# The row chain of nodes and sources in one pass of small steps on four PSUM banks

**Profiler page.** One profiled execution on the slowest core, in us unless ns is written; L12 is line 12 of the kernel. 1 busy time (PEld: TensorE's weight loads), 2 busy tenths in 40 slices (PEclk: granted clock), 3 DMA queues, 4 the chain that ended last, 5 costly groups with the idle time before them and its releaser, 6 DMA issues. The chain is left out here.

```text
span 4437.5 us, 54781 instructions
## 1 busy us (share of the span) xinstructions
PE 2908.7 (66%) x13218; PEld 2095.1 (47%) x13218; DVE 2588.8 (58%) x7447; ACT 1853.7 (42%) x4985; POOL 2531.6 (57%) x2608
## 2 busy tenths in 40 slices
PE   3555547888888888856566547875453333994695
PEld 2333324666666666634333324553443332984453
DVE  5555545666666666657666656885444664005884
ACT  0000005555555555536555553332443554331485
POOL 5777753444444444414355547885776875772376
PEclk9777777888887888868777768897666565675555
DMA  3444432222222222226545554332554554551342
GB/s 98 111 113 108 114 93 70 84 85 85 83 84 81 83 86 83 84 68 185 148 113 156 159 149 117 107 109 79 154 162 128 158 150 123 156 162 40 114 150 76
DMA packets 748530, 500.12 MB, mean 113 GB/s; under 512 B 52376, under 2 KB 705665, under 8 KB 748228
## 3 DMA queue, kind: packets, MB, share of 16 engines
q1 hardware_dynamic: 689926, 435.12, 33.8%
q0 software_dynamic: 51200, 49.58, 4.9%
q10 hardware_dynamic: 7200, 13.14, 1.0%
HBM read 330.24 MB, written 210.09 MB: 122 GB/s over the span
## 5 line engine op out<-in xcount | busy, mean ns | idle before, releaser
L1141 POOL TENSOR_TENSOR dense_u<-dense_x,c_b_p 125x1024 f32<-125x1024 f32 x100 | 235.0, 2350 | 695.5 <-DMA dense_x<-in_x 695.5
L1234 PE MATMUL dense_psO<-row_out,dense_x1T 128*125 128x130 f32 x1600 | 377.9, 324 | 16.2 <-DVE dense_out L1345 12.2
L1996 PE MATMUL conv_psA<-c_L_gnn_W,conv_agg 128*128 128x128 f32 x800 | 186.9, 428 | 301.9 <-DVE conv_agg L2044 301.9
L1235 PE MATMUL dense_psO<-hidden_out,dense_hT 128*125 128x130 f32 x1600 | 363.9, 315 | 0.0
L1234 PEld LDWEIGHTS dense_psO<-row_out,dense_x1T 128*125 128x125 f32 x1600 | 308.8, 233 | 99.7 <-issue 97.2
L366 DVE TENSOR_SCALAR h_hot_w<-h_row_nof,h_partsf 128x1024 bf16<-128x1024 int16 x400 | 175.4, 492 | 256.8 <-PE h_ps L412 256.4
L1996 PEld LDWEIGHTS conv_psA<-c_L_gnn_W,conv_agg 128*128 128x128 f32 x800 | 173.6, 329 | 315.7 <-DVE conv_agg L2044 315.7
L1372 POOL DMA_INDIRECT found<-node_table,src_ix x200 | 289.7, 1449 | 53.5 <-issue 46.8
L2443 POOL DMA_INDIRECT out<-b_out,out_ix x200 | 199.4, 997 | 184.3 <-ACT b_out L2432 124.0
L1235 PEld LDWEIGHTS dense_psO<-hidden_out,dense_hT 128*125 128x125 f32 x1600 | 296.8, 230 | 0.0
L557 POOL DMA_INDIRECT l_src<-d,found x200 | 248.1, 1241 | 70.5 <-issue 54.9
(11 more groups left out here) (376 smaller groups left out, 8108.4 us busy)
## 6 DMA issues: line engine op xcount, KB each, us to landing
dense_x<-in_x SPq DMA_DIRECT2D x100, 500.0 KB
out<-dense_out SPq DMA_DIRECT2D x100, 500.0 KB
s<-chain_s_x SPq DMA_DIRECT2D x75, 512.0 KB, 4.5
b_x<-d SPq DMA_DIRECT2D x100, 256.0 KB, 3.0
h_dst<-in_dst_ext ACTq DMA_DIRECT2D x50, 256.5 KB
s<-h_rows SPq DMA_DIRECT2D x50, 256.0 KB
d<-h_rows SPq DMA_DIRECT2D x50, 256.0 KB
b_src<-s SPq DMA_DIRECT2D x50, 256.0 KB
```

Of the source, the lines that this page charges most:

```text
L1141: pool.tensor_tensor(self.u[:, b], self.x[:, b], self.k.c["b_p"][0:self.P, 0:D].unsqueeze(1).to_broadcast([self.P, UT, D]), ALU.add).then_ ...
L1234: pe.matmul(self.tile(b, t), self.x1T[:, b, h, at:at + P], self.k.row_out[:], start=(t == lo), stop=False, skip_group_check=True)
L1235: last = pe.matmul(self.tile(b, t), self.hT[:, b, h, at:at + P], self.k.hidden_out[:], start=False, stop=(t == hi - 1), skip_group_check=True)
L1996: last = pe.matmul(psA[j][:, at], agg[:, j, at], c[weight][:], start=True, stop=True, skip_group_check=True)
```

**Starting point.**

| what | value |
|---|---|
| median time | 4414.64 us |
| the profiled execution's own time | 4439.24 us |
| its span in the trace | 4437.5 us |
| PE busy, share of the span | 2908.7 us, 66% |
| VectorE (DVE) busy | 2588.8 us, 58% |
| ScalarE (ACT) busy | 1853.7 us, 42% |
| GpSimd (POOL) busy | 2531.6 us, 57% |
| mean granted TensorE clock | 0.741 of full speed |
| DMA | 500.12 MB, mean 113 GB/s |

**Computes.**

```python
x = ln(x + L0(x))   # relu(agg @ Wp.T + bp + h); attention sum over the edges of a node
x = ln(x + L1(x))   # m = relu([h_src, h_dst] @ W_edge + b_edge); neigh = segment_sum(m, dst)
                    # relu(((1 + eps) * h + neigh) @ W1 + b1) @ W2 + b2
x = ln(x + L2(x))   # twice: h = relu((segment_sum(h[src] * out_norm * e_weight) * in_norm) @ W + b) + h
x = ln(x + L3(x))   # elu(sum over edges of softmax(scores) * (x @ kernel)[src] + bias)
```

**Patch.**

- `dense_pass` and `chain_pass` go, and `rows_pass` comes in their place: one pass over 125 units, of which the first 25 are the sources' (128 rows a tile) and the others the nodes' (125 rows a tile). A unit's work is cut into steps of 10 parts to a unit, and each engine's program takes the steps in the order of the parts. It uses four PSUM banks. The output product is copied to SBUF with its two extra columns, the square is taken from there, the scaled copy is made by ScalarE in place, and the mixing product goes to a PSUM bank of its own and is added by VectorE.
- The 200 gathers of found places move from the nodes' pass to `attention0_sum`, where GpSimd issues eight in each turn. What they feed, the edges' scale, is computed at its end, and takes in the targets' norm.
- `attention0_sum` computes its variances on VectorE and writes zeros for all but the first slot of a target.
- `edge_mlp` uses four banks and takes the normalised row from a sum of squares and a root, with weights whose mean has been taken out; before, it used statistics, moments and a power on GpSimd.
- The convolutions put the bias into PSUM with a product, leave out the scaling by the targets' norm, and take the root on ScalarE instead of GpSimd. These stages are written out in full instead of looped.
- `softmax3` uses two PSUM banks instead of four.

```diff
         prepare_weights(k)
         dense_constants(k)
         graph_and_scores(k)
-        dense_pass(k)
         softmax0(k)
+        k.rows = ChainRows(k, lasting, ctx)
+        rows_pass(k)
         attention0_sum(k)
-        chain_pass(k, "chain_s", D, k.tiles, k.s[0], None)
         edge_mlp(k)
         convolution(k, "conv1", k.s[2], k.d[2], None, "L2_gnn_W1", "b_conv1", k.dh)
         convolution(k, "conv2", k.sh, k.dh, k.d[2], "L2_gnn_W2", "b_conv2", k.d[3])
-        attention3_terms(k)
-        softmax3(k)
...
+class ChainRows:
...
+    PARTS = 10
+    GROUPS = ((0, 3), (3, 6), (6, 8))
+    AHEAD = 14
+    LENGTH = 32
...
+        self.x, self.z = sb("x", [D, 2, UT, D]), sb("z", [D, 2, UT, D + 2])
+        self.t, self.x1, self.square, self.x2, self.h1 = (sb(n, [D, UT, D]) for n in ("t", "x1", "square", "x2", "h1"))
+        self.x1T, self.hT = sb("x1T", [D, 2, CH]), sb("hT", [D, 2, CH])
+        self.stats = sb("stats", [D, UT, 6])
...
+        self.psT = [ctx.enter_context(k.nc.psum_tensor(f"rows_psT{h}", [D, CH], F32)) for h in (0, 1)]
+        self.psZ = [ctx.enter_context(k.nc.psum_tensor(f"rows_psZ{n}", [D, CH], F32)) for n in (0, 1)]
...
+    def unit(self, n, offset):
+
+        u, rest = divmod(n - offset, self.PARTS)
+        return u if rest == 0 and 0 <= u < self.units else None
+
...
+    def gpsimd(self, pool, count):
+        s, k = self.s, self.k
+        for n in self.span("gpsimd", count):
+            u = self.unit(n, 0)
+            if u is not None:
+                P = self.height(u)
+                pool.wait_ge(s["loaded"][u % 2], 16 * (u // 2 + 1))
+                if u > 0:
+                    pool.wait_ge(s["x1_ready"], u)
+                pool.tensor_tensor(self.t[0:P], self.x[0:P, u % 2], k.c["b_p"][0:P, 0:D].unsqueeze(1).to_broadcast([P, UT, D]),
+                                   ALU.add).then_inc(s["bias_added"], 1)
...
+    def vector(self, dve, count):
...
+                    dve.tensor_scalar(self.mixer[0:P, b, :, 0], m["r2"][0:P, b], 1.0, None, ALU.mult).then_inc(s["rr_ready"], 1)
+                    dve.memset(self.mixer[0:P, b, :, 1], 0.0)
+                    dve.scalar_tensor_tensor(m["gain"][0:P, b], m["r2"][0:P, b], 2.0, m["rz"][0:P, b], ALU.mult, ALU.mult).then_inc(s["gain_ready"], 1)
+                else:
+                    dve.wait_ge(s["sd3_ready"], self.dense_before(u) + 1)
+                    dve.reciprocal(self.mixer[0:P, b, :, 1], m["sd3"][0:P, b]).then_inc(s["r3_ready"], 1)
+                    dve.wait_ge(s["r3_ready"], self.dense_before(u) + 1)
+                    dve.tensor_tensor(self.mixer[0:P, b, :, 0], m["r2"][0:P, b], self.mixer[0:P, b, :, 1], ALU.mult).then_inc(s["rr_ready"], 1)
+                    dve.wait_ge(s["rr_ready"], u + 1)
+                    dve.scalar_tensor_tensor(m["gain"][0:P, b], self.mixer[0:P, b, :, 0], 2.0, m["rz"][0:P, b], ALU.mult, ALU.mult).then_inc(s["gain_ready"], 1)
+            u = self.unit(n, 1)
+            if u is not None:
+                P = self.height(u)
+                dve.wait_ge(s["bias_added"], u + 1)
+                dve.scalar_tensor_tensor(self.t[0:P], self.t[0:P], 0.0, self.x[0:P, u % 2], ALU.max, ALU.add).then_inc(s["t_ready"], 1)
+                dve.wait_ge(s["t_ready"], u + 1)
+                for t in range(UT):
+                    last = dve.bn_stats(self.stats[0:P, t], self.t[0:P, t])
+                last.then_inc(s["stats_ready"], 1)
...
+            u = self.unit(n, 14)
+            if u is not None:
+                P = self.height(u)
+                dve.wait_ge(s["square_ready"], u + 1)
+                dve.tensor_reduce(m["size"][0:P, u % 2], self.square[0:P], mybir.AxisListType.X, ALU.add).then_inc(s["size_ready"], 1)
+            for g, (lo, hi) in enumerate(self.GROUPS):
+                u = self.unit(n, 24 + g)
+                if u is not None:
+                    P, b = self.height(u), u % 2
+                    dve.wait_ge(s["scaled_ready"], u + 1)
+                    dve.wait_ge(s["rest_ready"], 3 * u + g + 1)
+                    dve.tensor_tensor(self.z[0:P, b, lo:hi, 0:D], self.z[0:P, b, lo:hi, 0:D], self.group((g + 1) % 2, g, D, P), ALU.add).then_inc(s["out_ready"], 1)
...
+            u = self.unit(n, 17)
+            if u is not None and self.is_source(u):
...
+                    dve.wait_ge(s["h1_ready"], before)
...
+    def scalar(self, act, count):
+        s, m, k = self.s, self.small, self.k
+        for n in self.span("scalar", count):
+            for g, (lo, hi) in enumerate(self.GROUPS):
+                u = self.unit(n, 11 + g)
+                if u is not None:
+                    P, b = self.height(u), u % 2
+                    if u > 1 and g == 0:
+                        act.wait_ge(s["stored_out"][b], 16 * (u // 2))
+                    act.wait_ge(s["z_ready"], 3 * u + g + 1)
+                    act.activation(self.z[0:P, b, lo:hi], self.group(g % 2, g, D + 2, P), ACT.Copy).then_inc(s["z_kept"], 1)
+            u = self.unit(n, 13)
+            if u is not None:
+                P = self.height(u)
+                act.wait_ge(s["z_kept"], 3 * u + 3)
+                if u > 0:
+                    act.wait_ge(s["size_ready"], u)
+                act.activation(self.square[0:P], self.z[0:P, u % 2, :, 0:D], ACT.Square).then_inc(s["square_ready"], 1)
+            u = self.unit(n, 15)
+            if u is not None:
+                P = self.height(u)
+                act.wait_ge(s["size_ready"], u + 1)
+                act.activation(m["sdz"][0:P, u % 2], m["size"][0:P, u % 2], ACT.Sqrt, bias=k.eps_ln[0:P, 0:1], scale=1.0 / D).then_inc(s["sdz_ready"], 1)
...
+            u = self.unit(n, 5)
+            if u is not None:
+                P, b = self.height(u), u % 2
+                if u > 0:
+                    act.wait_ge(s["x1T_ready"], 2 * u)
+                    if self.is_source(u - 1):
+                        act.wait_ge(s["stored_x1"], 16 * self.sources_before(u))
+                if self.is_source(u):
+                    act.wait_ge(s["shift_ready"], self.sources_before(u) + 1)
+                    for t in range(UT):
+                        last = act.activation(self.x1[0:P, t], self.t[0:P, t], ACT.Identity, bias=m["shift"][0:P, b, t:t + 1], scale=m["r1"][0:P, b, t:t + 1])
+                else:
+                    act.wait_ge(s["r1_ready"], u + 1)
+                    for t in range(UT):
+                        last = act.activation(self.x1[0:P, t], self.t[0:P, t], ACT.Copy, scale=m["r1"][0:P, b, t:t + 1])
+                last.then_inc(s["x1_ready"], 1)
...
+            u = self.unit(n, 7)
+            if u is not None:
+                half = UT // 2 * self.height(u)
+                for h in (0, 1):
+                    act.wait_ge(s["x1T_ready"], 2 * u + h + 1)
+                    if u > 0:
+                        act.wait_ge(s["z_ready"], 3 * u)
+                    act.activation(self.x1T[:, h, 0:half], self.psT[h][:, 0:half], ACT.Identity, bias=k.second_bias[:, 0:1]).then_inc(s["x1T_kept"], 1)
+            u = self.unit(n, 9)
+            if u is not None:
+                half = UT // 2 * self.height(u)
+                for h in (0, 1):
+                    act.wait_ge(s["hidden_ready"], 2 * u + h + 1)
+                    act.activation(self.hT[:, h, 0:half], self.psT[h][:, 0:half], ACT.Relu, bias=k.first_bias[:, 0:1]).then_inc(s["hT_ready"], 1)
+            u = self.unit(n, 21)
+            if u is not None:
+                P, b = self.height(u), u % 2
+                act.wait_ge(s["gain_ready"], u + 1)
+                if self.is_source(u):
+                    act.wait_ge(s["x2_ready"], self.sources_before(u) + 1)
+                for t in range(UT):
+                    last = act.activation(self.z[0:P, b, t, 0:D], self.z[0:P, b, t, 0:D], ACT.Copy, scale=m["gain"][0:P, b, t:t + 1])
+                last.then_inc(s["scaled_ready"], 1)
+
...
+            for g, (lo, hi) in enumerate(self.GROUPS):
+                u = self.unit(n, 10 + g)
+                if u is not None:
+                    P = self.height(u)
+                    pe.wait_ge(s["hT_ready"], 2 * u + 2)
+                    if g == 2:
+                        pe.wait_ge(s["z_kept"], 3 * u + 1)
+                    elif u > 1:
+                        pe.wait_ge(s["out_ready"], 3 * (u - 2) + (2 if g == 0 else 3))
+                    for t in range(lo, hi):
+                        h, at = t // (UT // 2), (t % (UT // 2)) * P
+                        tile = self.psZ[g % 2][0:P, (t - lo) * (D + 2):(t - lo + 1) * (D + 2)]
+                        pe.matmul(tile, self.x1T[:, h, at:at + P], k.row_out[:], start=(t == lo), stop=False, skip_group_check=True)
+                        last = pe.matmul(tile, self.hT[:, h, at:at + P], k.hidden_out[:], start=False, stop=(t == hi - 1), skip_group_check=True)
+                    last.then_inc(s["z_ready"], 1)
+            for g, (lo, hi) in enumerate(self.GROUPS):
+                u = self.unit(n, 23 + g)
```

(89 more changed lines are left out.)

1266 lines of the change are left out of this document (403 added, 863 removed).

**Outcome.** The kernel now needs 9.8% more time.

The changed kernel took 4841.91 us (median of four runs, 4836.88 to 4853.39), the kernel before 4411.59 us over the same comparison. The ratio is 1.098, with a 95% interval of 1.094 to 1.102: slower by almost a tenth. The forecast was 4650 us with an upper bound of 4790; the direction was right, the size was not.

A forecast was written before the change was run, and what follows sets the result against it. The nodes' pass was taken as bound by TensorE and ScalarE leaning on each other, the new unit by ScalarE's program order. 4415 + 308 + 100 - 75 - 85 - 10 = 4653; predicted 4650 us, between 4420 and 4790.

The forecast's parts named there:

- The pass as an in-order chain: New rows pass: ScalarE gets a second scaling, about 10.5 us a unit in all, and every wait lies in its program order.
- seven pieces of a unit: New pass's unit: 2.3 transposes/copies, 2.3 hidden products/ReLUs, 2.3 output/copy, 2.43 second scaling, 1.9 copies/square, 2.3 roots/sum, 2.43 first scaling.
- The unit's length: New rows pass: pieces come near 16 us a unit, taken as 15.5 for some overlap; 125 units cost 1938 us.
- The base of the subtraction: Nodes' pass and sources' stage before: taken as 1240 + 430 us, giving +308 for the new pass.
- filling and draining: New rows pass: 40 us to fill and drain, besides the 125 units.
- The first sum: Takes over 200 gathers; GpSimd, with the bias, needs about 335 us where it took 235: +100.
- The edge network: Loses the normalisation in parts from VectorE, busy 312 of 402 us: -75.
- The second convolution: Loses GpSimd's root (287 of 380 us) and falls to its gathers: -85.
- Smaller things: Remaining small changes, not itemised: -10 us.

**Why the prediction was right in its direction and wrong in its size.**

**Main cause.** The kernel became slower because the new pass over the rows costs 2132 us where the two stages it replaces took 1740. Its unit takes 16.83 us, and that is a single chain through ScalarE's and TensorE's program order. With the new pass alone put into the kernel before, the kernel took 4820 us (the kernel before 4421 in that comparison); the changed kernel took 4842, the kernel before 4412. Moving three roots to later places in ScalarE's program, with the same instructions and banks, took the unit to 15.60 us and the kernel to 4700 us. Eight banks instead of four, in the same order, left it at 4856 us. So the order of ScalarE's program is shown to be worth 154 of the 392 us. How the other 238 divide is open: ScalarE's second scaling (2.43 us a unit) and the clock have a part, and no run took the scaling out or gave eight banks an order of their own.

**The pass as an in-order chain: right.** The prediction said that every wait would lie in ScalarE's own program order, and listed seven pieces of a unit. The trace shows these pieces end to end, 16.71 us in the unit read, with ScalarE busy for 10.54 of them, where 10.5 was forecast. Of the nodes' pass before, the prediction has ScalarE busy for 7.1 us a unit; the window gives 7.0 (703.10 us for 100 units), and 7.8 for VectorE. The sum uses neither. The prediction also said that eight banks let one unit's output products run beside the next one's transposes; by themselves they do not, as eight banks in the new order gained nothing.

**The unit's length: the step that failed first.** The forecast added the seven pieces up to near 16 and took 15.5 "as some of it overlaps". That discount of 0.5 us had no ground: on this chain no piece overlaps another. Three pieces (first output product and copy; copies and square; root, sum of squares and root) were 0.8 us too long in sum: 2.13, 1.74 and 1.84 us instead of 2.3, 1.9 and 2.3. Two were too short: transposes and copies 2.70 instead of 2.3, hidden products and ReLUs 3.53 instead of 2.3. The last is the mis-sized term. A hidden product of 500 columns took 1.25 us on average in the nodes' pass before (249.4 us for 200, two instructions each) and 1.71 in the new pass (427.9 for 250):

```profile
L1217 PE MATMUL dense_psT<-dense_x1T,hidden_in 128*128 128x500 f32 x400 | 249.4, 710 | 50.8 <-ACT dense_x1T L1211 50.2
L1024 PE MATMUL rows_psT<-rows_x1T,hidden_in 128*128 128x500 f32 (+1 forms) x500 | 427.9, 1005 | 1.6 <-ACT rows_x1T L952 1.6
```

It now comes in a stretch of low clock. The windows of the changed kernel, with the granted clock third from the end:

```profile
2002.00:2004.00 2.00, 1.24 (x4) 0.65 (x4) 0.00 (x0) 1.97 (x5) 0.00 (x0) 1.00 0.05 18
2004.00:2007.00 3.00, 0.98 (x3) 0.29 (x2) 2.32 (x5) 1.64 (x7) 0.00 (x0) 0.93 0.00 0
2007.00:2013.50 6.50, 5.29 (x12) 2.71 (x12) 5.31 (x14) 3.68 (x9) 2.36 (x1) 0.51 0.25 74
2013.50:2018.70 5.20, 4.09 (x34) 3.71 (x33) 2.18 (x12) 3.25 (x10) 0.00 (x0) 1.00 0.30 107
```

After 5 us in which TensorE did 2.2 us of work, the clock stands at half (1.2 of 2.4 GHz) through the transposes and the hidden products. The Trainium skill says on its page "TensorE: Matmul & The Clock Gate" (section "HAM oscillation — how this bites in real kernels") that a product loop that waits for its data between short bursts starts each burst at the low clock. This trace agrees in pattern, with 0.51 in the stretch after the waits, though the longest single wait of TensorE in the unit is 1.8 us. In a run with six extra products a unit behind the last mixing product the high clock came back earlier, and the hidden products took 278.7 us in all instead of 427.9, 2.23 us a unit instead of 3.42. These 1.19 us are nearly the whole of the 1.23 by which the term was too small, so its miss is the low clock. That kernel was no faster (4885 us), as the extra products held up the transposes. With eight extra products a unit put into TensorE's waits the time fell by only 49 us, and the low stretch stayed in the unit read. The estimate had been read off a unit of the kernel before in which a hidden product ran at a granted clock of 1.00 and took 1.10 us:

```profile
1202.93 1.10 PE L1217 MATMUL dense_psT<-dense_x1T,hidden_in 128*128 128x500 f32 x2
```

In all the unit's error, 1.33 us times 125, is 166 us.

**The base of the subtraction: off by 70 us.** The two replaced stages were taken as 1240 and 430 us from rounded windows. From its first load to its end the one is 1283 us, and from first load to the next stage's first load the other is 457. By luck this hid 70 of the 166 us; filling and draining took 12 less than the 40 allowed. So the pass was forecast at +308 and measured at +392.

**The first sum, forecast at 100 us more for GpSimd's gathers: right.** It measured +107 (338 instead of 231 us). GpSimd issued 200 gathers of 1.0 us with 0.3 behind each and was busy for 263 of the 338 us; the sum's products waited 144 us for its bias addition.

**The edge network, forecast at 75 us less: wrong, it measured +15.** This is the second step that failed; it costs 90 us against the forecast, where the pass costs 84. The prediction took VectorE's 312 busy of 402 us as the bound. The change did take work away: VectorE fell from 316 to 227 us and GpSimd from 312 to 224. But TensorE had 308 busy of 414 us in the same row and keeps 326 of 429. The trace of the changed stage has the shape of the pass: on two shared banks the output product, its copy, the transposes of the sources and their copy follow each other. The load of the next sources waits for these late transposes, and GpSimd waited 109 us in 25 turns for that load (12 us in the kernel before):

```profile
3335.81 0.60 ACT L1463 ACTIVATE l_z<-l_psY 128x512 f32<-128x512 f32 x1 [4.27 <-DVE l_x L1521]
...
3336.88 0.60 PE L1442 MATMUL l_psY<-c_identity,l_src 128*128 128x128 f32 x4
...
3337.51 0.36 SPq L1380 DMA_DIRECT2D l_src<-s  x1
...
3341.08 1.00 POOL L524 DMA_INDIRECT l_src<-d,found  x1 [5.86 <-DMA l_src<-s]
```

That this ring sets the stage is argued from the trace; no run changed its order.

**The second convolution, forecast at 85 us less as GpSimd's roots go: right.** It measured -75, as GpSimd's roots went and its gathers stayed (206 busy of 311 us, where it had 287 of 386). Smaller things were -10 in the forecast and -35 measured.

The terms together missed by 84 + 90 + 7 + 10 - 25 = 166 us; the medians differ by 26 us more than the two profiles.

**What to carry to other kernels.**

When two engines hand a unit back and forth, add up the pieces of one unit along the program order of the engine that all of them pass through, and take no discount for overlap unless the program has another unit's work in the wait. Price a product at the clock that the new order will leave it, not at that of the unit it was read from. Before work is taken off an engine, look at the busy time of every engine of that stage: in the edge network 89 us less on VectorE shortened nothing, as TensorE was as busy (308 of 414 us) and, by the trace, its order stood behind it. And where an engine runs in order, put a small operation that waits for another engine behind the large work that is already ready: moving three roots of 0.3 us gave 142 us.

**What the runs showed of the hardware that was not expected.**

GpSimd held VectorE up. A VectorE operation on 8 elements a partition took 0.17 us by itself and 2.31 us when it started 0.06 us after GpSimd's addition of 1,024 elements; both ended within 0.02 us of each other. In the changed kernel a reciprocal, which has one input, took 0.20 us inside such an addition, and the operation of two inputs behind it 2.06. In a run in which ScalarE's two scalings were moved to earlier places in its program, the held operation came onto the chain: TensorE waited 227 us for what stood behind it, instead of 1.6, and the kernel took 4910 us instead of 4842. The Trainium skill says on its page "SBUF — State Buffer" (section "Who interferes with whom") that a VectorE operation with two inputs in SBUF contends with a GpSimd operation that reads SBUF, and that this contention is an exclusive lock, which an operation with one such input does not meet outside the two-port modes. The trace agrees.

The granted clock fell in every unit: no transpose of the pass took less than 415 ns, where in the nodes' pass before half of them took 272 or less. Yet in the nodes' units TensorE never waited longer than 1.9 us, and in the run with eight extra products in its waits the clock fell after 9 us in which TensorE was busy for 7.1.
